# Two-stage audio tower with routed experts: who scales the expert weights and when, row buffers, and the order of the first loads

**Profile.** The page is one execution under the profiler, slowest core; times in us unless marked ns, Lnnn a source line. Parts: engine busy times, 40 slices in busy tenths (PEclk is TensorE's granted clock), DMA queues, the critical chain, the costliest instruction groups (busy, mean ns, idle before and its releaser), DMA issues.

```text
span 1051.3 us, 26729 instructions
## 1 busy us (share of the span) xinstructions
PE 952.8 (91%) x7952; PEld 926.0 (88%) x7952; DVE 855.0 (81%) x1816; ACT 627.8 (60%) x1466; POOL 253.7 (24%) x220
## 2 busy tenths in 40 slices
PE   0888786339999999999999999999999999999995
PEld 0777675339999999999999999999999999999994
DVE  1686866738988888888888888888888888888864
ACT  1234324148766777766677776677776677776642
POOL 0234666510212111112111112111122211111222
PEclk9988876559999999999999999999999999999998
DMA  8799998463100100000103486200000000000000
GB/s 231 278 414 346 344 327 331 162 195 93 30 10 10 13 13 10 10 10 10 13 10 102 123 259 187 57 11 12 10 10 10 12 11 13 10 10 10 8 9 8
DMA packets 57207, 98.07 MB, mean 93 GB/s; under 512 B 9245, under 2 KB 38141, under 8 KB 57053
## 3 DMA queue, kind: packets, MB, share of 16 engines
q1 hardware_dynamic: 42426, 89.29, 24.7%
q0 software_dynamic: 14752, 8.44, 5.9%
HBM read 270.52 MB, written 35.97 MB: 292 GB/s over the span
## 4 chain that ended last, share of the span: by engine, by line
PE 83%; DVE 6%; DMA 5%; ACT 2%; issue 2%; POOL 1%; SPq 0%; POOLq 0%; DVEq 0%; ACTq 0%
PE bank L996 50%; PE bank L1008 25%; PE bank L345 3%; DMA routed<-rows,pos 3%; DMA wg<-wgate 2%; PE bank L450 1%; ACT rows L521 1%; PE bank L985 1%; PE bank L397 1%; PE bank L438 1%; POOL routed L596 1%; DVE st L659 1%; PE bank L386 0%; ACT y L473 0%; DVE topi L806 0%
## 5 line engine op out<-in xcount | busy, mean ns | idle before, releaser
L996 PE MATMUL bank<-feat_in,wb 128*128 128x128 f32 x4752 | 543.9, 276 | 2.9 <-DVE feat_in L1329 2.9
L996 PEld LDWEIGHTS bank<-feat_in,wb 128*128 128x128 f32 x4752 | 538.3, 193 | 3.3 <-DVE feat_in L1329 3.2
L1008 PE MATMUL bank<-wb,feat_mid 128*128 128x128 f32 x2376 | 279.0, 277 | 6.6 <-DVE feat_mid L1375 6.6
L1008 PEld LDWEIGHTS bank<-wb,feat_mid 128*128 128x128 f32 x2376 | 273.3, 194 | 7.0 <-DVE feat_mid L1375 7.0
L1177 POOL DMA_INDIRECT out<-ye,tag x66 | 117.2, 1776 | 490.1 <-ACT ye L1115 456.1
L1088 ACT ACTIVATE g<-bank 128x256 f32<-128x256 f32 x66 | 25.3, 384 | 233.3 <-PE bank L996 233.3
L1369 DVE SCALAR_TENSOR_TENSOR feat_mid<-u_mid,p_mid 128x256 f32<-128x256 f32 x264 | 94.5, 420 | 2.2
L1056 ACT ACTIVATE dist_mid<-u_mid 128x256 f32<-128x256 f32 x264 | 87.5, 405 | 1.4 <-DVE u_mid L1337 1.4
L1185 POOL DMA_DIRECT2D tag<-routed x66 | 37.5, 569 | 187.0 <-DMA out<-ye,tag 170.8
L1355 DVE TENSOR_TENSOR a_mid<-a_mid,m_mid 128x1024 f32<-128x1024 f32 x66 | 80.7, 1222 | 1.0 <-ACT a_mid L1106 1.0
L1363 DVE SCALAR_TENSOR_TENSOR p_mid<-a_mid,z_mid 128x1024 f32<-128x1024 f32 x66 | 80.5, 1220 | 0.1
(11 more groups left out here) (132 smaller groups left out, 952.2 us busy)
## 6 DMA issues: line engine op xcount, KB each, us to landing
wb<-w_scaled SPq DMA_DIRECT2D x396, 512.0 KB
wst<-wraw SPq DMA_DIRECT2D x48, 576.0 KB, 8.5
wb<-wbase SPq DMA_DIRECT2D x396, 64.0 KB
w_scaled<-wst SPq DMA_DIRECT2D x48, 512.0 KB, 7.7
xr<-routed SPq DMA_DIRECT2D x66, 64.0 KB, 1.9
xs<-x SPq DMA_DIRECT2D x8, 250.0 KB, 6.6
out<-h SPq DMA_DIRECT2D x8, 234.0 KB
tag<-routed POOLq DMA_DIRECT2D x66, 1.0 KB, 2.0
```

The costliest lines, as they stand in the source:

```text
L996: mm = pe.matmul(hid_ps[p][k // 2][:, k % 2, :], wb[k][:, c, :], feat_in[p][:, c, :], start=(c == 0), stop=(c == KC - 1))
L1008: mm = pe.matmul(y_ps[p], feat_mid[p][:, c, f, :], wb[4 + f][:, c, :], start=(f == 0 and c == 0), stop=(f == 1 and c == KC - 1))
```

**Starting point.**

| what | value |
|---|---|
| profiled execution | 1053.04 us, span 1051.3 us |
| TensorE (PE) busy | 952.8 us, 91% of the span |
| VectorE (DVE) busy | 855.0 us, 81% |
| ScalarE (ACT) busy | 627.8 us, 60% |
| GpSimd (POOL) busy | 253.7 us, 24% |
| first matmul of the first tile (L996) | at 227.69 us |
| chain that ended last | PE 83%, DVE 6%, DMA 5%, ACT 2%, issue 2%, POOL 1% |

**Task.**

```python
# x: 32 x 125 x 64; after the windows 32 x 117 tokens of 128 features (3744 tokens)
v = conv(x, kernel) * where(wnorm < 1, 1, 1 / (wnorm + 1e-7))   # wnorm: norm of x over the window
h = relu(tanh(v) + bias)
h = h + (causal_decayed_scores(layernorm(h)) @ V) @ Wo + bo       # k_t, v_t, q_t, decay 0.9
xt = layernorm(h)
topw, sel = top_k(xt @ gate_w.T, 2)                               # 8 experts, 2 per token
def kan_linear(x, base_w, spline_w, scaler):
    sb = b_splines(x)                                             # 8 cubic bases per feature
    return silu(x) @ base_w.T + einsum('nic,oic->no', sb, spline_w * scaler[..., None])
for i in range(8):
    h1, h2 = kan_linear(xt, ...1[i]), kan_linear(xt, ...2[i])     # 128 -> 256
    ey = kan_linear(h1 * h2, ...3[i])                             # 256 -> 128
    out = out + wt_i * ey
return h + out
```

**Change tried.**

- The first 18 weight units are still multiplied on VectorE, two per step; the first six (the first expert) go straight into the matmul tiles and not through DRAM. The factor 1/6 is moved out of the weights into the bases.
- The other 30 are multiplied on GpSimd: six after it has issued the last scatter, twelve before the first tile's output is added, and three after each of the first four tiles' adds. SyncE stores and loads them between the first eight tiles.
- Every expert gets at least one tile, so that the expert of tile t is at most number t.
- `rows` and `pos` have three buffers, where they had two.
- The inputs are issued before the weights, and the weights wait until the inputs have landed; the window norms are made in two parts.
- The order of the steps on VectorE, TensorE and ScalarE within a pipeline step is changed.

```diff
-WPS = -(-NWB // NSTEP)
+WPS = 2
+NWG = 18
+SLOTS = 8
 AHEAD = 6
...
-        rows = [sb(f"rows{p}", [S, GB, TOPK, RW]) for p in range(2)]
+        rows = [sb(f"rows{p}", [S, GB, TOPK, RW]) for p in range(3)]
...
+        def sp_raw(sp, n):
+            if n >= NWB:
+                return
+            old = n - SLOTS
+            if old >= NBLK:
+                sp.wait_ge(w_stored[old % SLOTS], stores(old))
+            sp.dma_start(wst[n % SLOTS][:], wraw[n]).then_inc(w_loaded[n % SLOTS], 16)
+
+        def sp_unit(sp, n):
+            q = n % SLOTS
+            if n < NWG:
+                sp.wait_ge(s["w_scaled_by_dve"], n + 1)
+            else:
+                sp.wait_ge(s["w_scaled_by_pool"], n - NWG + 1)
+            if n >= NBLK:
+                sp.dma_start(w_scaled[n], wst[q][:, 0:BLK]).then_inc(w_stored[q], 16)
+            sp_raw(sp, n + AHEAD)
...
+        def sp_expert_stored(sp, e):
+            for n in range((e + 1) * NBLK - SLOTS, (e + 1) * NBLK):
+                if n >= NBLK:
+                    sp.wait_ge(w_stored[n % SLOTS], stores(n))
...
-            nc.vector.scalar_tensor_tensor(w3, w3, 1.0 / 6.0, scaler, ALU.mult, ALU.mult
-                                           ).then_inc(s["w_scaled_up"], 1)
+            to = wb[n][:, 0:NB] if n < NBLK else w3
+            nc.vector.tensor_tensor(to, w3, scaler, ALU.mult).then_inc(s["w_scaled_by_dve"], 1)
+
+        def pool_weight(pool, n):
+            pool.wait_ge(w_loaded[n % SLOTS], 16 * (n // SLOTS + 1))
+            w3, scaler = unit(n)
+            pool.tensor_tensor(w3, w3, scaler, ALU.mult).then_inc(s["w_scaled_by_pool"], 1)
...
@@ act_x2, dve_ids, dve_rows
-            if due(g - 1):
-                act.wait_ge(rows_sent[p], nth(g - 2, p, GB * TOPK))
+            if due(g - 2):
+                act.wait_ge(rows_sent[g % 3], all_sent(g - 3))
...
@@ sync
             sp.dma_start(xt[:], xtok).then_inc(xt_loaded, 16)
+            sp_group(sp, 0)
+            sp.dma_start(wc[:], wconv).then_inc(n_ld, 16)
             sp.dma_start(cst[:], consts).then_inc(n_ld, 16)
...
+            held(sp)
             for n in range(AHEAD):
-                sp.dma_start(wst[n][:], wraw[n]).then_inc(w_loaded[n], 16)
+                sp_raw(sp, n)
+            for k in range(NBLK):
+                sp.dma_start(wb[k][:, NB], wbase[k]).then_inc(blk_loaded[k], 16)
...
-            for t in range(1, 4):
-                load_rows(t + 2, t % 2)
-                first_blocks(t)
-            with sp.Fori(2, NT // 2 - 1) as j:
+            units = {0: range(18, 24), 1: range(24, 30), 2: range(30, 36), 3: range(36, 39),
+                     4: range(39, 42), 5: range(42, 45), 6: range(45, 48), 7: ()}
+            for t in range(8):
+                if t > 0:
+                    load_rows(t + 2, t % 2)
+                    if t > 3:
+                        last_blocks(t - 3)
+                    sp_expert_stored(sp, t)
+                    first_blocks(t)
+                for n in units[t]:
+                    sp_unit(sp, n)
+            with sp.Fori(4, NT // 2 - 1) as j:
...
@@ tensor
+                pe_logits(pe, it - 2)
                 pe_scores(pe, it - 1)
-                pe_logits(pe, it - 2)
...
@@ gpsimd
             pool_rows(pool, NG - 1, 0, GB * TOPK)
+            for n in range(NWG, 24):
+                pool_weight(pool, n)
...
             load_tags(0, 0)
             load_tags(1, 1)
-            add(0, 0)
-            load_tags(2, 0)
-            add(1, 1)
-            load_tags(3, 1)
-            with pool.Fori(1, NT // 2 - 1) as j:
+            for n in range(24, 36):
+                pool_weight(pool, n)
+
+            for t in range(4):
+                add(t, t % 2)
+                load_tags(t + 2, t % 2)
+                for n in range(36 + 3 * t, 39 + 3 * t):
+                    pool_weight(pool, n)
+            with pool.Fori(2, NT // 2 - 1) as j:
...
@@ vector
-            link(nc.vector.tensor_scalar(cnt_i[:], count[:], float(TS - 1), None, ALU.add))
+            link(nc.vector.tensor_scalar(cnt_i[:], count[:], float(TS - 1), float(TS), ALU.add, ALU.max))
```

More of the change, by code:

```diff
@@ L35 @@
 NWB = NE * NBLK
-WPS = -(-NWB // NSTEP)
+WPS = 2
+NWG = 18
+SLOTS = 8
 AHEAD = 6
+EARLY = 2 * GB
 EPS_LN = 1e-5
@@ L41 @@
 H_GRID = 2.0 / 5
-ROOT3 = 3.0 ** 0.5
+ROOT_HALF = 0.5 ** 0.5
+ROOT_SIXTH = 6.0 ** -0.5
 assert NT % 2 == 0 and NG % 2 == 0
@@ L129, in audio_tower @@
         tile_new = sb("tile_new", [1, NT + 1], I32)
+        wb = [sb(f"wb{k}", [D, KC, D]) for k in range(NBLK)]
+        wst = [sb(f"wst{q}", [D, RAW]) for q in range(SLOTS)]
         held_by[0] = groups_memory
@@ L173, in audio_tower @@
         placek = [sb(f"placek{p}", [S, GB, TOPK, NE]) for p in range(2)]
-        pos = [sb(f"pos{p}", [S, GB * TOPK], I32) for p in range(2)]
+        pos = [sb(f"pos{p}", [S, GB * TOPK], I32) for p in range(3)]
         start_at = [sb(f"start_at{p}", [D, NE]) for p in range(2)]
-        wst = [sb(f"wst{q}", [D, RAW]) for q in range(2 * WPS)]
         groups_memory.close()
         held_by[0] = ctx
-        wb = [sb(f"wb{k}", [D, KC, D]) for k in range(NBLK)]
         xr = [sb(f"xr{p}", [TS, D]) for p in range(2)]
@@ L220, in audio_tower @@
         place_ps = bank[7][:, 64:64 + (GB + 1) * NE].rearrange("p (b n) -> p b n", b=GB + 1)
-        wsq_ps = bank[7][0:S, 0:B]
+        wsq_ps = [bank[k][0:S, 0:B] for k in (7, 3)]
         wvo_ps = bank[6][:, 0:D]
@@ L240, in audio_tower @@
             "place_ready", "placek_ready", "pos_ready", "start_ready",
-            "w_scaled_up", "setup", "table", "pad_rows", "tables_ready",
+            "w_scaled_by_dve", "w_scaled_by_pool", "setup", "table", "pad_rows", "tables_ready",
             "pad_sent", "zeros_sent",
@@ L252, in audio_tower @@
         h2_stored = [sem(f"h2_stored{p}") for p in range(2)]
-        rows_sent = [sem(f"rows_sent{p}") for p in range(2)]
+        rows_sent = [sem(f"rows_sent{p}") for p in range(3)]
         row_loaded = [sem(f"row_loaded{p}") for p in range(2)]
         tag_loaded = [sem(f"tag_loaded{p}") for p in range(2)]
-        w_loaded = [sem(f"w_loaded{q}") for q in range(2 * WPS)]
-        w_stored = [sem(f"w_stored{q}") for q in range(2 * WPS)]
+        w_loaded = [sem(f"w_loaded{q}") for q in range(SLOTS)]
+        w_stored = [sem(f"w_stored{q}") for q in range(SLOTS)]
         blk_loaded = [sem(f"blk_loaded{k}") for k in range(NBLK)]
@@ L266, in nth, with all_sent, stores @@
             return 8 * each * (n - p + 2)
+        def all_sent(g):
+            return 16 * GB * TOPK * (g // 3 + 1)
+        def stores(n):
+            return 16 * len([u for u in range(n % SLOTS, n + 1, SLOTS) if u >= NBLK])
         NPARAM = 5
@@ L286, in sp_group @@
             sp.dma_start(xs[p][:], x2[:, g * GB * L:(g + 1) * GB * L]).then_inc(x_loaded[p], 16)
-        def sp_weights(sp, it):
[L290 to L300, removed]
+        def sp_raw(sp, n):
[14 more added lines that the diff above has]
+            sp_raw(sp, n + AHEAD)
+        def sp_weights(sp, it):
+            for n in range(it * WPS, min(it * WPS + WPS, NWG)):
+                sp_unit(sp, n)
[3 more added lines that the diff above has]
+                    sp.wait_ge(w_stored[n % SLOTS], stores(n))
         def sp_h2(sp, g):
@@ L309, in sp_h2, with unit @@
                          ).then_inc(h2_stored[p], 16)
+        def unit(n):
+            w3 = wst[n % SLOTS][:, 0:BLK].rearrange("p (c o) -> p c o", c=NB)
+            return w3, wst[n % SLOTS][:, BLK:RAW].unsqueeze(1).broadcast_to([D, NB, D])
         def dve_weight(dve, it, i):
             n = it * WPS + i
-            if n >= NWB:
+            if n >= NWG:
                 return
[L316 to L319, removed]
-            nc.vector.scalar_tensor_tensor(w3, w3, 1.0 / 6.0, scaler, ALU.mult, ALU.mult
-                                           ).then_inc(s["w_scaled_up"], 1)
+            dve.wait_ge(w_loaded[n % SLOTS], 16 * (n // SLOTS + 1))
+            w3, scaler = unit(n)
[3 more added lines that the diff above has]
+            pool.wait_ge(w_loaded[n % SLOTS], 16 * (n // SLOTS + 1))
+            w3, scaler = unit(n)
+            pool.tensor_tensor(w3, w3, scaler, ALU.mult).then_inc(s["w_scaled_by_pool"], 1)
+        PARTS = ((0, EARLY), (EARLY, B))
         def pe_setup(pe):
-            pe.wait_ge(s["xsq_ready"], 1)
-            pe.matmul(wsq_ps, const("band", L), xsq[:], start=True, stop=True).then_inc(s["window_sums"], 1)
+            for part, (lo, hi) in enumerate(PARTS):
+                pe.wait_ge(s["xsq_ready"], part + 1)
+                pe.matmul(wsq_ps[part][:, lo:hi], const("band", L), xsq[:, lo:hi], start=True, stop=True
+                          ).then_inc(s["window_sums"], 1)
             pe.matmul(wvo_ps, wa[:, D:2 * D], wa[:, 3 * D:4 * D], start=True, stop=True)
@@ L372, in pe_kq @@
                 pe.wait_ge(s["am_ready"], g)
+            else:
+                pe.wait_ge(s["wsq_ready"], 2)
```

(123 more changed lines are left out.)

8 lines of the change are left out of this document (3 added, 5 removed).

**Forecast.** The prediction took the first stage as bound by a chain through all engines, the second by TensorE. From 1052 us it subtracted 21 gained and added 34 lost: 1065 us, range 1034 to 1084.

**After the run.** Slower: a run takes 6.0% more time than it did.

The changed kernel takes 1115.24 us, median of 1111.97 to 1118.1, against 1052.94 us: a ratio of 1.0595 (95% interval 1.0552 to 1.0638), 62 us slower. The profiled execution took 1118.1 us, its span is 1116.5 us.

A forecast was written before the change was run, and what follows sets the result against it.

The forecast's parts named there:

- 21 us as gained ahead of the tiles: First stage: earlier inputs 7 us, third buffer 12 us, fewer VectorE multiplications 2 us, so 21 us earlier into the tiles.
- 34 us as lost beside them: First eight tiles: mid 31 us for 24 GpSimd units, and about 3 us for six units ahead of the tiles.
- late stores: Tiles: the last units' stores come late, some 6 us at tile seven, offsetting the 21 us gain.
- case for the other side: Tiles: GpSimd only waits, VectorE is never held up, only late stores offset the 21 us: 1037 us; faster had 0.36.
- 13 us of slack: First eight tiles: VectorE, busy for 654 of 751 us, can lose 13% of some 100 us before TensorE waits.
- They seem to exclude each other: VectorE and GpSimd: a small GpSimd operation took 1.01 us, but 1.91 us where VectorE was in a wide multiplication.
- six units and 3 us ahead of the tiles: Before the tiles: six GpSimd units delay the first bases by about 3 us.
- 24 units and 31 us beside them: First eight tiles: 24 GpSimd units take 29 to 58 us from VectorE; less 13, that is 16 to 45, mid 31.
- 1.2 and 2.4 us as bounds: GpSimd unit's length: at least VectorE's 1.2 us, at most twice that, as no row has a wide GpSimd operation.
- The 12 us for the third row buffer: First stage: scatter waits of 6.5 to 7 us go, about 2 us for each of three steps, 6 for one.
- TensorE's stalls would refill what the scatter waits free: First stage: TensorE is busy for 23.3 of 30 us beside a scatter wait; its stalls refill part of the gain.
- The 30 units less on VectorE: First stage: VectorE loses 30 multiplications of 1.2 us, a few of them on the path, 2 us gained.

**Why the prediction was wrong.**

The prediction said slower, 1065 us in a range of 1034 to 1084. The kernel is slower, but at 1115 us: it took 21 us as gained ahead of the tiles and 34 us as lost beside them, and both terms were too small: 39 us were gained up to the first row load, and 104 lost behind it, 21 of them ahead of the first tile and 83 over the first nine tiles.

**The main cause of the loss is SyncE's queue, which the sum left out.** Over the first nine tiles the changed kernel loses 83 us. SyncE stores and reloads the weight units between the tiles, and the rows and blocks of the next tiles stand behind them in its one order. As three units wait on GpSimd for the add of a tile, that makes a loop: tile, add (3.9 us), three multiplications (7.0 us), store, row load, next tile, 24 to 30 us instead of 12.2. With only the row loads and last blocks put ahead of the units, the kernel took 1079 us, 36 less. With SyncE freed of the units entirely and GpSimd's work kept, tiles 0 to 9 took 132 us instead of 189, and the kernel 1071. The prediction had seen late stores, but as 6 us at the seventh tile and only in its case for the other side. The failed step is that it priced the new work by what it takes from VectorE (29 to 58 us less 13 us of slack), and did not follow SyncE's program through one tile.

**That GpSimd and VectorE exclude each other was right, and it stops VectorE.** "They seem to exclude each other" came from a 1.01 us operation that took 1.91. In the changed kernel a VectorE multiplication of 0.69 us takes 21.3 us beside runs of GpSimd multiplications; with memsets of the same length, which read nothing, it takes 0.69 us again and the kernel 19 us less. The Trainium skill ("SBUF — State Buffer", "Who interferes with whom") says that a VectorE instruction with two SBUF inputs contends with a GpSimd instruction that reads SBUF, not with one that only writes: the pair of runs agrees. The Trainium skill ("SBUF — State Buffer", "Summary: rules for kernel authors") has the second one blocked until the first finishes; here it was blocked through the rest of one run of six, two tag loads and the whole next run, and the measurement decides.

**The price of this exclusion was too low, and in the wrong place.** The prediction put six units and 3 us ahead of the tiles, and 24 units and 31 us beside them. But 12 units run ahead of the first tile, and that costs 20.7 us, as VectorE did not take turns with them. Each cause can be priced without the other. With memsets, which leave VectorE alone, nothing is lost ahead of the first tile and 87 us over nine tiles: that is the queue, with the traffic in it. With SyncE free and the multiplications kept, 26 us are lost over nine tiles and 34 ahead of them, where 18 units now run: 60 us, against 34 in the sum. So the exclusion alone was mis-sized too; together the two cost 104 us, as most of VectorE's stops beside the tiles are hidden by the queue. The 13 us of slack did not show: the 12 units beside the tiles cost 26 us, about what 12 of 2.35 us last.

**A unit's length lay at the upper bound.** The sum took 1.2 and 2.4 us as bounds and a value between them; a unit has a median of 2.35 us, 2.42 on average. The Trainium skill ("GPSIMD Engine Reference", "3.1 Elementwise — side-by-side cycle accounting") has 4497 ns for 2048 elements, and half of it, an estimate of 2.25 us, lies close to that.

**The gain ahead of the tiles was mis-sized in its parts.** The last input landed 2.6 us earlier, not 7: without the weights beside them the inputs moved at 154 GB/s in the first 13 us, and still landed only at 17.8. The 12 us for the third row buffer do not show: with it taken back alone from the kernel that has all 48 units on VectorE, that kernel took 1026.9 us against 1023.7. Even without the buffer its first row load is 26 us earlier than in the kernel before. By what is left over, most of that comes from the new order of the steps and the smaller edits beside it; no run shows it alone. The prediction held that TensorE's stalls would refill what the scatter waits free; instead TensorE did 192 instructions in a stretch where it had done 136. The 30 units less on VectorE were put at 2 us. Moving them and their traffic out of the first stage gave about 10 or more: 189.1 us to the first row load with them, 174 to 179 in five kernels without them.

The strongest case for the other side, VectorE never held up, did not occur. Nor did taking VectorE's stop away make the kernel faster than before: it took 1096 us. What remains open is which of the edits to the first stage gives its gain, and how much of the block loads' lateness before 300 us is SyncE's waits and how much the weight traffic.

**What to carry to other kernels.**

Work that is moved off a full engine brings its loads and stores along, and they join an issuing engine's single order of work: follow that order through one iteration and ask what stands behind each wait, before counting what the work takes from the engines. A loop of output, filler work, store and next input sets the pace even where every engine in it has time to spare. GpSimd work that reads SBUF is best kept out of places where VectorE is on the chain, and not put on end.

**What the hardware showed that was not expected.**

VectorE and GpSimd alternated at some places and not at others. Ahead of the first tile GpSimd's instructions on end kept VectorE out for 21.3 us, with 12 instead of six on end for 34.9 us, and across 1.2 us of tag loads. In a later run of six, VectorE got in between units; the timeline of the changed kernel shows operations of 1.22 us that take 3.4, one unit each:

```profile
228.60 3.37 DVE L1430 TENSOR_TENSOR a_mid<-a_mid,m_mid 128x1024 f32<-128x1024 f32 x1
231.90 3.35 DVE L1432 SCALAR_TENSOR_TENSOR z_mid<-z_mid,m_mid 128x1024 f32<-128x1024 f32 x1
```

The first two of these six lasted 2.62 and 3.23 us instead of 2.35, so both engines lost. With SyncE free of the units, three units from 262.9 us kept one VectorE operation out for 8.4 us, and three from 319.4 us let one operation in after each of them. What decides between the two is not shown.

A stall costs more than its length. From 334.0 to 343.6 us TensorE was busy for 0.84 us. The 36 matmuls of a last layer that came next took 6.73 us, and 4.18 us in the kernel before. The granted clock was 0.50 of full speed from 343.65 to 348.5 us, the 1.2 GHz level, where the matmuls stood 0.21 us apart, and 1.00 from 349.0 to 350.4, the 2.4 GHz level, where they stood 0.11 us apart. In the kernel before it was 1.00 from 305 to 310 us. The two lines are of the changed kernel's and the earlier kernel's timeline.

```profile
343.65 6.73 PE L1075 MATMUL bank<-wb,feat_mid 128*128 128x128 f32 x36
```

```profile
305.32 4.18 PE L1008 MATMUL bank<-wb,feat_mid 128*128 128x128 f32 x36
```
